# State-space loop: the B-C product computed beside the state read-out, in the output's bank, and copied behind the skip term

### What is the reference?

```python
x, Bm, Cm = silu(conv(xBC)) split            # 32 heads of 64; 8 groups with a state of 32
dt = softplus(dt + dt_bias); a = exp(dt * -exp(A_log))
states = associative_scan(a, dt * x * B)      # over the sequence
y = einsum('blhps,blhs->blhp', states, C) + D_param * x
y = y * silu(z)
y = rms_norm_per_group(y) * norm_w
out = y @ W_out + b_out
```

### What was edited?

B moves to rows 0 to 31 of a tile of 64 rows, whose rows 32 to 63 hold C; another copy of C stays on rows 0 to 31. The state, the decay of a chunk and the product that updates the state move to rows 32 to 63. The B-C product leaves the gate's bank for columns 256 to 383 of the bank of the output projection, and is issued after the turn, directly ahead of the state read-out, which becomes a function of its own (`carried`). ScalarE's copy of the product (`cb`) moves behind the skip term, and with it the semaphore `s_zs`. The output projection waits for that copy, as does GpSimd's mix. ScalarE's activation that wrote B on 32 rows now writes 64.

```diff
-                nc.tensor.matmul(psT[0:S, 0:W], M["last_row"][:, :], ...
+                nc.tensor.matmul(psT[S:2 * S, 0:W], M["last_row"][:, :], ...
...
-            bT, cT = ([s.sb(f"{n}T{j}", [S, L]) for j in range(2)] for n in "bc")
+            bc = [s.sb(f"bcT{j}", [2 * S, L]) for j in range(2)]
+            cT = [s.sb(f"cT{j}", [S, L]) for j in range(2)]
...
-            state = s.sb("state", [S, HG, PD])
+            state = s.sb("state", [2 * S, HG, PD])
...
                 def gate(it, n):
...
+                    last.then_inc(s_z, 1)
...
                 def scores(it, n):
...
-                    if c == 0:
-                        pe.wait_ge(s_ft, unit_at(it, mm + 1, 0))
-                    nc.tensor.matmul(psZ[:, 0:P], bT[mm % 2][:, chunk], cT[mm % 2][:, chunk], start=True, stop=True)\
-                        .then_inc(s_z, 1)
+                    if n >= AHEAD:
+                        pe.wait_ge(s_x, it * N + (n - 2))
+                    nc.tensor.matmul(psO[:, D:D + P], bc[mm % 2][0:S, chunk], cT[mm % 2][:, chunk], start=True, stop=True)\
+                        .then_inc(s_cb, 1)
...
+                def carried(it, p):
+
+                    (slot, b, c), mm = steps[p], p // NC
+                    if c > 0:
+                        pe.wait_ge(s_ys, it * N + (p + 1))
+                        pe.wait_ge(s_S, it * NS + (st_at(p - 1) + 2))
+                        nc.tensor.matmul(psY[:, GF:2 * GF], bc[mm % 2][S:2 * S, c * P:(c + 1) * P],
+                                         state[S:2 * S, :, :].rearrange("s h d -> s (h d)"), start=True, stop=True)
...
                 def output(it, p):
                     pe.wait_ge(s_lo, it * N + (p + 2))
                     pe.wait_ge(s_x, it * N + (p + 1))
+                    if there(it, p + 3):
+                        pe.wait_ge(s_zs, it * N + (p + 5))
...
                     if there(it, n):
                         decays(it, n)
                         gate(it, n)
-                        scores(it, n)
                         tokens(it, n)
                     if there(it, n - 2):
                         turn(it, n - 2)
+                    if there(it, n):
+                        scores(it, n)
+                    if there(it, n - 1):
+                        carried(it, n - 1)
                     if there(it, n - 1):
                         mix(it, n - 1)
...
-                        nc.scalar.activation(bT[mm % 2][:, :], acc[j][0:S, :], ACT.Silu)
+                        nc.scalar.activation(bc[mm % 2][:, :], acc[j][0:2 * S, :], ACT.Silu)
                         nc.scalar.activation(cT[mm % 2][:, :], acc[j][S:2 * S, :], ACT.Silu).then_inc(s_ft, 1)
...
                         nc.scalar.activation(zs[n % 4][:, :], psZ[:, P:P + GF], ACT.Silu)
-                        nc.scalar.activation(cb[j][:, :], psZ[:, 0:P], ACT.Copy).then_inc(s_zs, 1)
...
                         last.then_inc(s_xs, 1)
+                        act.wait_ge(s_cb, it * N + (n + 1))
+                        nc.scalar.activation(cb[j][:, :], psO[:, D:D + P], ACT.Copy).then_inc(s_zs, 1)
```

More of the change, by code:

```diff
@@ L1722, in mamba @@
         cp = keep.sb("decay_from_start", [P, NT, H])
-        tot = keep.sb("decay_of_chunk", [S, NT, H])
+        tot = keep.sb("decay_of_chunk", [2 * S, NT, H])
         aT = keep.sb("decay_parts", [3 * H, T], BF16)
@@ L1902, in _ @@
                 pe.wait_ge(s_cps, 1)
-                nc.tensor.matmul(psT[0:S, 0:W], M["last_row"][:, :], cp[:, :, :].rearrange("p t h -> p (t h)"),
+                nc.tensor.matmul(psT[S:2 * S, 0:W], M["last_row"][:, :], cp[:, :, :].rearrange("p t h -> p (t h)"),
                                  start=True, stop=True).then_inc(s_tot, 1)
@@ L1977, in _ @@
                 dve.wait_ge(s_tot, 1)
-                nc.vector.tensor_copy(tot[:, :, :], psT[0:S, 0:W].rearrange("p (t h) -> p t h", h=H))
+                nc.vector.tensor_copy(tot[S:2 * S, :, :], psT[S:2 * S, 0:W].rearrange("p (t h) -> p t h", h=H))
         with Stage(nc, name + "m") as s:
@@ L2002, in mamba @@
                 "tap", "pad", "proj", "xr", "tap0", "conv_chain", "conv", "feat"))
+            s_cb = s.sem("cb")
             (s_a, s_z, s_xt, s_zs, s_xs, s_scan, s_xdt, s_mt, s_xe, s_y, s_st, s_yo, s_ys, s_sc, s_S) = (
@@ L2148, in gate @@
                     for k in range(KD):
-                        product(nc, psZ[:, P:P + GF], [a[:, k, tt * P:(tt + 1) * P] for a in xT],
-                                [a[:, k, :] for a in wz[slot]], False, k == KD - 1)
+                        last = product(nc, psZ[:, P:P + GF], [a[:, k, tt * P:(tt + 1) * P] for a in xT],
+                                       [a[:, k, :] for a in wz[slot]], False, k == KD - 1)
+                    last.then_inc(s_z, 1)
                 def decays(it, n):
@@ L2177, in tokens @@
                     chunk = slice(c * P, (c + 1) * P)
+                    if c == 0:
+                        pe.wait_ge(s_ft, unit_at(it, mm + 1, 0))
                     pe.wait_ge(s_xs, it * N + (n + 1))
@@ L2181, in tokens @@
                         nc.tensor.transpose(psX[:, k * P:(k + 1) * P], feat[mm % 2][k][:, chunk], ident[:, :])
-                    nc.tensor.transpose(psX[:, GF:GF + S], bT[mm % 2][:, chunk], ident[0:S, 0:S]).then_inc(s_xt, 1)
+                    nc.tensor.transpose(psX[:, GF:GF + S], bc[mm % 2][0:S, chunk], ident[0:S, 0:S]).then_inc(s_xt, 1)
+                def carried(it, p):
[5 more added lines that the diff above has]
+                                         state[S:2 * S, :, :].rearrange("s h d -> s (h d)"), start=True, stop=True)
                 def mix(it, p):
@@ L2190, in mix @@
                     pe.wait_ge(s_ys, it * N + (p + 1))
[L2191 to L2194, removed]
                     for h in range(HG):
@@ L2201, in mix @@
                         pe.wait_ge(s_S, it * NS + (st_at(p) + 1))
-                        nc.tensor.matmul(psS[0:S, 0:GF], bt[j][:, :], xde[j][:, :, :].rearrange("p h d -> p (h d)"),
+                        nc.tensor.matmul(psS[S:2 * S, 0:GF], bt[j][:, :], xde[j][:, :, :].rearrange("p h d -> p (h d)"),
                                          start=True, stop=True).then_inc(s_st, 1)
@@ L2373, in step @@
                         if c < NC - 1:
-                            ps3 = psS[0:S, 0:GF].rearrange("s (h d) -> s h d", h=HG)
+                            ps3 = psS[S:2 * S, 0:GF].rearrange("s (h d) -> s h d", h=HG)
                             dve.wait_ge(s_st, it * NS + (st_at(p) + 1))
                             if c == 0:
-                                nc.vector.tensor_copy(state[:, :, :], ps3).then_inc(s_S, 1)
+                                nc.vector.tensor_copy(state[S:2 * S, :, :], ps3).then_inc(s_S, 1)
                             else:
                                 nc.vector.tensor_tensor(
-                                    state[:, :, :], state[:, :, :],
-                                    tot[:, tt, heads].unsqueeze(2).to_broadcast([S, HG, PD]), ALU.mult)\
+                                    state[S:2 * S, :, :], state[S:2 * S, :, :],
+                                    tot[S:2 * S, tt, heads].unsqueeze(2).to_broadcast([S, HG, PD]), ALU.mult)\
                                     .then_inc(s_sc, 1)
                                 dve.wait_ge(s_sc, it * (2 * NB * (NC - 2)) + (p // NC * (NC - 2) + c))
-                                nc.vector.tensor_tensor(state[:, :, :], ps3, state[:, :, :], ALU.add).then_inc(s_S, 1)
+                                nc.vector.tensor_tensor(state[S:2 * S, :, :], ps3, state[S:2 * S, :, :], ALU.add).then_inc(s_S, 1)
                     if there(it, n - 3):
```

### What does the profiler show before the change?

The page is one execution under the profiler, slowest core; times in us unless marked ns, Lnnn a source line. Parts: engine busy times, 40 slices in busy tenths (PEclk is TensorE's granted clock), DMA queues, the critical chain, the costliest instruction groups (busy, mean ns, idle before and its releaser), DMA issues. The chain is left out here.

```text
span 3122.3 us, 46570 instructions
## 1 busy us (share of the span) xinstructions
PE 2802.5 (90%) x14336; PEld 1959.9 (63%) x14336; DVE 2013.1 (64%) x3589; ACT 1360.0 (44%) x3252; POOL 1388.1 (44%) x1438
## 2 busy tenths in 40 slices
PE   5996499999999998599759999988999995999998
PEld 2664267677677776266437888865455543788887
DVE  5322699899899998522265556564888876455554
ACT  2221356556566654222132222234988883222222
POOL 3332277677677766233222112105888882121210
PEclk8998699999999998699879999987999997999999
DMA  6112200000000000511211100000000001110000
GB/s 227 43 44 73 34 14 1 15 14 14 2 14 14 14 1 10 192 43 43 72 44 31 31 15 15 0 16 1 1 1 1 0 1 39 31 31 15 15 0 27
DMA packets 113038, 93.58 MB, mean 30 GB/s; under 512 B 58589, under 2 KB 100094, under 8 KB 112838
## 3 DMA queue, kind: packets, MB, share of 16 engines
q1 hardware_dynamic: 101126, 68.29, 7.4%
q0 software_dynamic: 7488, 18.63, 2.0%
q10 hardware_dynamic: 4224, 4.19, 0.4%
HBM read 76.39 MB, written 16.53 MB: 30 GB/s over the span
## 5 line engine op out<-in xcount | busy, mean ns | idle before, releaser
L1459 POOL TENSOR_TENSOR atm_probs_lo<-atm_probs,atm_probs_hi 128x512 fp32r<-128x512 f32 x256 | 329.5, 1310 | 77.4 <-ACT atm_probs_hi L1579 77.1
L553 ACT ACTIVATE f_e_h_hi<-f_e_h 128x512 fp32r<-128x512 f32 x192 | 121.4, 632 | 528.8 <-DVE f_e_h L645 528.8
L515 POOL TENSOR_TENSOR f_e_g_hi<-f_e_raw_g,zero 128x768 fp32r<-128x768 f32 x16 | 23.6, 1473 | 630.8 <-PE f6x_O L76 268.6
L2089 POOL TENSOR_TENSOR ssmm_mix<-ssmm_decay,ssmm_cb 128x512 f32<-128x512 f32 x128 | 189.7, 1482 | 190.1 <-DVE ssmm_decay L2350 177.0
L652 DVE TENSOR_TENSOR f_e_h_lo<-f_e_h,f_e_h_hi 128x512 fp32r<-128x512 f32 x192 | 160.2, 835 | 161.6 <-ACT f_e_h_hi L553 161.6
L2327 DVE SCALAR_TENSOR_TENSOR ssmm_conv<-ssmm_padded,ssm_conv_w_x,ssmm_conv 128x512 f32<-128x512 f32 x198 | 210.1, 1061 | 48.3 <-ACT ssmm_conv L2259 46.0
L1626 DVE TENSOR_REDUCE atm_row_max<-atm_S 128x1 f32<-128x512 f32 x256 | 168.3, 677 | 19.8 <-PE atm_S L1500 19.4
L1578 ACT ACTIVATE atm_probs<-atm_T 128x512 f32<-128x512 f32 x256 | 154.2, 602 | 45.5 <-PE atm_T L1519 44.4
L1579 ACT ACTIVATE atm_probs_hi<-atm_T 128x512 fp32r<-128x512 f32 x256 | 155.4, 607 | 0.0
L2350 DVE TENSOR_TENSOR_SCAN ssmm_decay<-ssmm_ps_decay,head_delta 128x512 f32<-128x512 f32 x128 | 154.9, 1210 | 0.0
L2196 PEld LDWEIGHTS ssmm_ps_y<-ssmm_xdt,ssmm_mix 128*128 128x128 f32 x1024 | 127.3, 195 | 33.2 <-issue 33.1
(11 more groups left out here) (678 smaller groups left out, 8922.0 us busy)
## 6 DMA issues: line engine op xcount, KB each, us to landing
f_w_g<-in_L_ffn_w_dram SPq DMA_DIRECT2D x16, 512.0 KB, 8.6
f_w_u<-in_L_ffn_w_dram SPq DMA_DIRECT2D x16, 512.0 KB, 9.2
f_w_d<-in_L_ffn_w_dram SPq DMA_DIRECT2D x16, 512.0 KB, 10.0
f_e_raw_g<-in_L_ffn_wg_dram SPq DMA_DIRECT2D x32, 192.0 KB, 2.7
f_e_raw_u<-in_L_ffn_wu_dram SPq DMA_DIRECT2D x32, 192.0 KB, 3.6
f_e_raw_d<-in_L_ffn_wd_dram SPq DMA_DIRECT2D x16, 384.0 KB, 4.3
ssmn_back<-f_y_rows SPq DMA_DIRECT2D x8, 512.0 KB, 6.1
f4n_back<-f_y_rows SPq DMA_DIRECT2D x8, 512.0 KB, 6.5
```

Of the source, the lines that this page charges most:

```text
L1459: nc.gpsimd.tensor_tensor(pr[j][1][:, :], pT[j][:, :], pr[j][0][:, :], ALU.subtract)\
L2089: nc.gpsimd.tensor_tensor(mt[j][:, :, :], lt[j][:, :, :], cb[j][:, :].unsqueeze(1).to_broadcast([P, HG, P]), ALU.mult)\
```

### What were the times without the change?

| what | value |
|---|---|
| median of 3 runs | 3127.2 us (3124.67 to 3127.61) |
| the profiled execution, its own time | 3123.98 us |
| its span in the profile | 3122.3 us |
| mean granted TensorE clock | 0.939 |
| busy share: PE, VectorE, ScalarE, GpSimd | 90%, 64%, 44%, 44% |
| state-space loop, 386 to 1245 us of the span | 859 us |
| busy in the loop: PE, VectorE, ScalarE, GpSimd | 843.69, 773.86, 501.84, 613.38 us |

### What was expected?

TensorE's instruction stream was taken to set the 6.59 us step before, a ring through GpSimd, VectorE and ScalarE after: 7.03 us plus about 0.1 and 0.1, so 7.25. Over 127 steps that adds 84 us to 3127: 3210 us, range 3160 to 3255.

### What happened to the run time?

New time over old: 1.032, so slower.

The changed kernel takes 3223.42 us (median of 4 runs, 3218.43 to 3238.81) against 3127.4 us: 1.032 times the time of before, with a 95% interval of 1.0303 to 1.0338. The profiled execution is the slowest of the four, 3238.8 us with a span of 3237.1 us, so its stretches are up to half a per cent longer than the median's.

A forecast was written before the change was run, and what follows sets the result against it.

The forecast's parts named there:

- The ring closes, and sets the step: State-space loop: GpSimd's mix waits for ScalarE's late copy, closing a chain through GpSimd, VectorE and ScalarE; step 7.25 us, not 6.59.
- A turn takes 7.03 us: State-space loop, mix to next mix: the sum of the pieces' durations and handovers read from the kernel before, 7.03 us.
- a flat step of 6.59: State-space loop before the change: 128 chunks of 6.59 us each, set by TensorE's instruction stream.
- 0.1 us for collisions: Where GpSimd and VectorE collide in the loop, slower instructions should add about 0.1 us to the turn.
- The first chunk of a batch adds 0.1 us on average: First chunk of each batch: its tap waits for a projection now behind the later copy, about 0.1 us on average.
- TensorE's idle time costs nothing, as it lies inside the ring: Output projection in the loop: its wait for the copy leaves PE idle, but inside the ring; no time was added.
- The output projection's wait for the same copy is covered by the ring: TensorE in the loop: the output projection also waits for the late copy, but inside the GpSimd ring; nothing added.
- The saving on TensorE is then worth nothing: B-C product beside the read-out: full overlap in 96 chunks saves at most 46 us, worth nothing once the ring holds.
- The 84 us that were forecast: State-space loop: a step of 7.25 us instead of 6.59 gives 0.66 x 127 = 84 us more.

### Why was the prediction right, and where its steps were not?

The main cause of the slowdown is the place of ScalarE's copy of the B-C product, behind the skip term. Moving that copy alone, in the kernel before, made it take 3223.2 us against 3124.2, while the full change takes 3223.4 against 3127.4. It is not the only cause in the changed kernel: with the copy put back early there, 60 us of the loss stayed, by other waits that are told below. With the late copy, GpSimd's mix waits for the copy, and so a ring closes from chunk to chunk: mix, decayed values, y_sum, gating, tap (one step of VectorE's convolution), scan, xdt, skip term, copy.

- *The ring closes, and sets the step.* This held. In the changed kernel the mix waited for the copy 107 times in 800 us, 349.0 us in all, and in one turn each piece starts within 0.2 us of the end of the one before it. When spare matmuls kept TensorE's clock up in the changed kernel, the steps inside a batch were still 6.48 to 6.97 us, where they had been 6.06 to 6.51.
- *A turn takes 7.03 us, and about 7.25 with collisions and the first chunk's delay, in place of a flat step of 6.59.* Mis-sized at both ends. A turn in the trace takes 6.52 us. Of the missing 0.51 us, 0.50 is the decayed values: they were entered at 1.08 us, a duration measured while VectorE ran a tap beside them, and in the changed kernel none of them has a tap beside it and their median is 0.64 us. By the Trainium skill, page "SBUF — State Buffer", section "SBUF: two separate sides", GpSimd and VectorE share one pair of ports as an exclusive lock, which a VectorE instruction with two inputs in SBUF takes against a GpSimd instruction that reads SBUF. A tap has two such inputs, and the two durations agree with that. Closing the ring made its own pieces shorter, where I had added 0.1 us for collisions. A ring of 6.52 us costs time all the same, because 6.59 was only the mean of the steps before: inside a batch they took 6.06 to 6.51 us, and 7.58 over its edge.
- *The first chunk of a batch adds 0.1 us on average.* Far too small, and it made up for the term before. With only the copy moved in the kernel before, the three steps inside a batch grew by 0.44, 0.46 and 0.48 us, which is 44 us over 32 batches, and the step over the batch's edge by 1.80 us, 58 us over 32. TensorE's lower clock, 0.90 in the loop there too, is likely a part of that: in the changed kernel with its clock kept up by spare matmuls, the edge was 0.69 us longer than before. How much of the 1.80 us is clock was not measured.
- *TensorE's idle time costs nothing, as it lies inside the ring.* This is the step that failed. Behind its idle time its clock fell to half for stretches: the granted clock in the loop fell from 0.98 to 0.90, and behind a gap of 2.00 us the projection's matmuls came 0.43 us apart instead of 0.23. With spare matmuls, which nothing reads, in the gaps of the changed kernel the clock was 0.98 again and the time fell by 30 us, to 3193.4 (27 us if each is measured against the kernel before of its own call). This agrees with the Trainium skill, page "TensorE: Matmul & The Clock Gate", section "Part 1: The HAM clock gate", by which activity releases the throttle and its lack brings back half the rate.
- *The output projection's wait for the same copy is covered by the ring.* Nearly so. With the product in another bank and no such wait, the changed kernel took 3206.6 us, 14 to 17 us less. Put alone into the kernel before, a wait of the output projection for the skip term cost 65 us, at a granted clock of 0.94, so it closes a second ring. The two losses don't add up in the changed kernel.
- *The saving on TensorE is then worth nothing.* It was worth less than that. The overlap is real: product and read-out start 0.01 us apart, where the product alone held TensorE for 0.41 us before. That agrees with the Trainium skill, page "TensorEngine Tiling (Array Packing)", section "Key Properties", by which different tiles can work in parallel. But with the copy put back early, the changed kernel still took 3184.2 us, 60 us more than before. TensorE reached its wait for the gated y too early (112.8 us of idle time ahead of the turn, matmuls and weight loads counted together, where it had been 9.4), and its clock in the loop fell to 0.91. Filling that gap with spare matmuls brought 26 us back (3158.7 us).

So the direction and its cause were foreseen, but that the number came out 13 us from the median is in part luck: terms missed in opposite ways. The 84 us that were forecast were one ring of 7.25 us in each step, at an unchanged clock. Of the 96 us measured, 69 stay at the clock of before, where the ring was priced at 84, and 27 go with the fallen clock, which had been put at nothing. Nor were the steps alike: 7.47, 6.61 and 7.01 us inside a batch, and 8.77 over its edge.

Two things stay open. The 34 us that remain with the copy early and the gap filled weren't tracked down; the step from the third chunk to the fourth is 0.54 us longer than before in that kernel, and the mix waits for the copy again about once in each batch (29 times in 800 us, 75.6 us in all), as the product now stands behind TensorE's turn. No run shows what this wait is worth. And the kernel before with only the copy late was not run with its gaps filled, so what is left at the clock of before is known only for the full change (69 us).

### What carries over to other kernels?

When one engine's small copy moves behind another wait, follow it around: find who reads it, what that reader releases, and whether the chain comes back to the copy in the next step. Price the ring by its pieces as they run when the ring holds, since pieces that collided before may not collide then. Compare it with each step and not with their mean, and look at the odd step (here the batch's edge) by itself. Work taken from an engine that runs without a gap is no gain if it only makes the engine wait. On TensorE the wait can cost more than the work did: here the saved work was 0.41 us in 96 chunks, 39 us, and the fallen clock alone cost 26 to 30 us.

### What did the runs show of the hardware?

- Gaps of 0.9 to 2.0 us in TensorE's otherwise dense work were often followed by several microseconds at 1.2 GHz: over 825 us of the loop the granted clock was 0.90 in the changed kernel, which with two levels is an estimated 165 us at the lower one, against 33 us at the 0.98 of before. Adding 18 spare matmuls per batch made the kernel 30 us faster, with the granted clock in the loop at 0.98 instead of 0.90.
- GpSimd's 128x256 product of `xdt` and the decays has a median of 1.07 us in the kernel before and of 0.64 us in the changed kernel. Before, the 90 of the 128 products that took over 1 us all had a tap of VectorE beside them, and the 38 shorter ones (0.62 to 0.83 us) had none; in the changed kernel none had one, and none took over 0.81 us. The two engines hold each other up in turn: at 812.30 us of the trace before, the mix takes 1.28 us; a tap that starts 0.16 us behind it takes 1.68 us, where others take 0.75; and the product that follows the mix at 813.54 us ends at 814.62, 0.48 us behind the tap.
- Two fp32 products of 32 rows each, on rows 0 to 31 and 32 to 63 and into two banks, ran side by side: in the changed kernel it took 0.63 us from the start of the first (820.56) to the first mix product (821.19), as long as the read-out alone took before (811.25 to 811.88).
